# Expert stage of a transformer layer: row normalisation on GpSimd, splits made from PSUM, a shorter router

**Profile.** One profiled execution on the slowest core, in us unless ns is written; L12 is line 12 of the kernel. 1 busy time (PEld: TensorE's weight loads), 2 busy tenths in 40 slices (PEclk: granted clock), 3 DMA queues, 4 the chain that ended last, 5 costly groups with the idle time before them and its releaser, 6 DMA issues.

```text
span 2615.8 us, 36034 instructions
## 1 busy us (share of the span) xinstructions
PE 2424.2 (93%) x13182; PEld 1404.9 (54%) x13182; DVE 1695.9 (65%) x2851; ACT 1273.1 (49%) x1803; POOL 1837.8 (70%) x1350
## 2 busy tenths in 40 slices
PE   7899999999999999999999999999978888888988
PEld 4445454544445454544545454444456766666666
DVE  4666657576666657566665757566867667676765
ACT  1344444444444444444444444444446767676666
POOL 2577776868677676767777686777756666676767
PEclk7899999999999999999999999999989999999999
DMA  1000000000000000000000000001000000000000
GB/s 55 5 9 1 13 1 13 1 13 6 8 13 1 13 1 13 1 13 13 1 13 1 13 1 13 9 1 52 18 21 21 13 25 13 25 13 25 17 17 21
DMA packets 59419, 34.20 MB, mean 13 GB/s; under 512 B 4022, under 2 KB 58340, under 8 KB 58988
## 3 DMA queue, kind: packets, MB, share of 16 engines
q1 hardware_dynamic: 57452, 30.55, 4.1%
q10 hardware_dynamic: 1792, 1.36, 0.2%
HBM read 23.51 MB, written 8.39 MB: 12 GB/s over the span
## 4 chain that ended last, share of the span: by engine, by line
PE 64%; POOL 14%; issue 9%; DVE 9%; ACT 4%; POOLq 0%; DMA 0%; DVEq 0%; SPq 0%; ACTq 0%
PE ps_out L1276 17%; POOL gated_lo L578 13%; PE ps_pair L1235 6%; PE ps_pair L1258 5%; PE ps_prep L1217 4%; PE ps_pair L1264 4%; PE ps_pair L1260 4%; PE ps_pair L1262 4%; ACT probs L653 3%; DVE neg_max L885 3%; PE ps_prep L1210 3%; PE ps_sum L1288 2%; PE ps_post L1313 2%; PE ps_post L1303 2%; PE ps_prep L1212 2%
## 5 line engine op out<-in xcount | busy, mean ns | idle before, releaser
L885 DVE TENSOR_REDUCE neg_max<-ps_pair 128x2 f32<-128x1024 f32 x512 | 601.4, 1218 | 74.0 <-PE ps_pair L1235 73.9
L653 ACT ACTIVATE probs<-ps_pair 128x1024 f32<-128x1024 f32 x512 | 501.8, 1027 | 201.7 <-PE ps_pair L1264 199.7
L578 POOL TENSOR_TENSOR gated_lo<-gated,gated_hi 128x512 fp32r<-128x512 f32 x320 | 421.2, 1331 | 208.7 <-ACT gated_hi L706 168.6
L1276 PE MATMUL ps_out<-probs,v_sb 128*64 128x512 f32 x2048 | 507.6, 617 | 0.0
L561 POOL TENSOR_TENSOR probs_sum<-probs_sum,probs 128x1024 f32<-128x1024 f32 x128 | 304.7, 2381 | 205.2 <-ACT probs L653 205.2
L557 POOL TENSOR_TENSOR probs_sum<-probs 128x1024 f32<-128x1024 f32 x128 | 303.8, 2373 | 175.0 <-ACT probs L653 173.5
L564 POOL TENSOR_TENSOR probs_sum<-probs_sum,probs 128x1024 f32<-128x1024 f32 x128 | 302.9, 2366 | 18.9 <-POOL probs_sum L561 0.9
L855 DVE TENSOR_TENSOR rope_c<-ps_prep,cos_sb 128x256 f32<-128x256 f32 (+1 forms) x180 | 108.5, 603 | 268.3 <-PE ps_prep L1212 268.0
L663 ACT ACTIVATE o_t<-ps_out 128x512 f32<-128x512 f32 x128 | 76.5, 598 | 394.0 <-PE ps_out L1276 394.0
L1276 PEld LDWEIGHTS ps_out<-probs,v_sb 128*64 128x64 f32 x2048 | 127.0, 139 | 230.8 <-issue 222.3
L1258 PE MATMUL ps_pair<-q_block,k_pair 64*128 64x512 f32 x1024 | 230.5, 446 | 8.3 <-DVE neg_max L885 8.3
(11 more groups left out here) (201 smaller groups left out, 4532.2 us busy)
## 6 DMA issues: line engine op xcount, KB each, us to landing
x_in<-in_L_attn_x_dram SPq DMA_DIRECT2D x16, 256.0 KB, 3.2
x_again<-in_L_attn_x_dram SPq DMA_DIRECT2D x16, 256.0 KB, 3.5
x_after_attention<-y_t SPq DMA_DIRECT2D x16, 256.0 KB, 2.4
x_in<-x_after_attention SPq DMA_DIRECT2D x16, 256.0 KB, 2.9
xe_again<-x_after_attention SPq DMA_DIRECT2D x16, 256.0 KB, 3.2
out_dram<-out_sb SPq DMA_DIRECT2D x16, 256.0 KB, 2.3
sel_raw<-const_sel_dram SPq DMA_DIRECT2D x1, 1024.0 KB, 7.4
spread_raw<-const_spread_dram SPq DMA_DIRECT2D x1, 1024.0 KB, 7.2
```

Of the source, the lines that this page charges most:

```text
L578: nc.gpsimd.tensor_tensor(gated_lo[:, c % RING, :], gated[:, c % RING, :], gated_hi[:, c % RING, :].bitcast(F32), ALU.subtract).then_inc(g ...
L653: nc.scalar.activation(probs[:, s % 4, :, :], ps_pair[s % 2][:], ACT.Exp).then_inc(exp_done, 1)
L885: nc.vector.reduce_max(neg_max[:, group % 2, qt, pair % GP:P:HD], ps_pair[i][:], AX_X, negate=True).then_inc(max_done, 1)
L1276: last = mm(ps_out[HD * j:HD * j + HD, :], v_sb[b % 2][:, kt, kv * HD:(kv + 1) * HD], probs[:, s % 4, j, :], start=(kt == 0), stop=(kt == ...
```

**Starting point.**

- time, median of 3 runs (lowest, highest): 2615.67 us (2613.04, 2617.01)
- the profiled execution: time, span: 2617.59 us, 2615.8 us
- TensorE matmul busy: 2424.2 us, 93% of the span
- VectorE (DVE) busy: 1695.9 us, 65%
- ScalarE (ACT) busy: 1273.1 us, 49%
- GpSimd (POOL) busy: 1837.8 us, 70%
- mean granted TensorE clock: 0.965

**Reference program.**

```python
def _L0_ffn_ref(x, router_w, router_b, w1, b1, w2, b2, sw1, sb1, sw2, sb2):
    xf = x.reshape(-1, d_)
    probs = jax.nn.softmax(xf @ router_w + router_b, axis=-1)     # 64 experts
    tw, ti = jax.lax.top_k(probs, K)                              # K = 8
    tw = tw / jnp.sum(tw, axis=-1, keepdims=True)
    def body(acc, p):
        W1, B1, W2, B2, e = p
        h = jax.nn.silu(xf @ W1 + B1) @ W2 + B2                   # 32 hidden units each
        cw = jnp.sum(jnp.where(ti == e, tw, 0.0), axis=-1)
        return (acc + cw[:, None] * h, None)
    routed, _ = jax.lax.scan(body, jnp.zeros_like(xf), (w1, b1, w2, b2, jnp.arange(w1.shape[0])))
    shared = jnp.sum(jax.vmap(shared_mlp)(sw1, sb1, sw2, sb2), axis=0)   # 2 experts, 256 hidden units
    return (routed + shared).reshape(b_, s_, d_)

x = x + _layernorm(attention(_layernorm(x)))
x = x + _layernorm(_L0_ffn_ref(_layernorm(x), ...))
```

**Patch.** GpSimd normalises the rows (`norm_xe_out`), directly behind its own `rstd_of`, and no longer VectorE. ScalarE rounds the transposed rows straight from PSUM to the high part (`round_xe`); VectorE subtracts that from PSUM for the low part and makes the full copy `xe_t` that the router's product reads. The three operations that divide the exponentials by their sum are left out, since the weights are divided by the sum of the eight largest anyway. The weights of the tokens are written twice in one operation, transposed, and split in PSUM's layout behind the transpose. The result of a batch is copied with its bias by VectorE at slot 1 (`copy_ye`), before by ScalarE at slot 0. The tables of slots are moved to fit.

```diff
-    ROUTER_AT = {"stats": -8, "out": -6, "turn": -4, "split": -3, "logits": -2, "shift": -1, "exp": 0, "probs": 1,
-                 "top": 2, "match": 3, "pick": 4, "weigh": 5, "low": 6, "turn_weights": 9, "copy": 10}
-    Y_TURN, Y_STATS, Y_NORM, Y_SUM = 2, 7, 9, 11
-    ROUTE = 11
+    ROUTER_AT = {"stats": -8, "turn": -3, "split": -2, "logits": -1, "shift": 0, "exp": 1,
+                 "top": 2, "match": 3, "pick": 4, "weigh": 5, "turn_weights": 8, "copy": 9}
+    Y_TURN, Y_STATS, Y_NORM, Y_SUM = 3, 6, 10, 12
+    ROUTE = 8
...
+        def norm_xe_out(c):                      # GpSimd's program
+            pool.wait_ge(norm_rstd, c.nth(1, 1))
+            if c.has(ROUTE_PE, 1 - ROUTE_PE):
+                pool.wait_ge(prep_pe2, c.nth(ROUTE_PE, 1 - ROUTE_PE))
+            for t in range(TT):
+                last = nc.gpsimd.tensor_scalar(x_norm[:, t, :], x_in[:, t, :], mean_var[:, 2, t, 0:1], rstd[:, 2, t:t + 1],
+                                               ALU.subtract, ALU.mult)
+            last.then_inc(norm_dve, 1)
...
                 if n:
                     rstd_of(2, n, norm_stat, norm_rstd, norm_chain, n.const + 1)
+                    norm_xe_out(n)
...
-        def copy_xe(c):                          # ScalarE's program
-            act.wait_ge(prep_pe2, c.nth(ROUTE_PE, 1))
-            if c.has(2, 0):
-                act.wait_ge(split_dve, c.nth(2, 0))
-            nc.scalar.activation(xe_t[:], ps_prep[:], ACT.Copy).then_inc(xe_copied, 1)
+        def round_xe(c):
+            act.wait_ge(prep_pe2, c.nth(ROUTE_PE, 1))
+            if c.has(CHUNKS, -CHUNKS):
+                act.wait_ge(up_done, c.nth(CHUNKS, -CHUNKS))
+            nc.scalar.activation(xe_hi[c.parity][:], ps_prep[:], ACT.Copy).then_inc(xe_rounded, 1)
...
-        def norm_xe_out(c):                      # VectorE's program from here on
-            dve.wait_ge(norm_rstd, c.nth(1, 1))
-            if c.has(ROUTE_PE, 1 - ROUTE_PE):
-                dve.wait_ge(prep_pe2, c.nth(ROUTE_PE, 1 - ROUTE_PE))
-            for t in range(TT):
-                last = normalise(2, x_norm, x_in, t)
-            last.then_inc(norm_dve, 1)
-
         def split_x(c):
-            dve.wait_ge(xe_copied, c.nth(1, 1))
-            if c.has(CHUNKS, -CHUNKS):
-                dve.wait_ge(up_done, c.nth(CHUNKS, -CHUNKS))
-            nc.vector.tensor_copy(xe_hi[c.parity][:], xe_t[:]).then_inc(split_dve, 1)
-            dve.wait_ge(split_dve, c.nth(2, 1))
-            nc.vector.tensor_tensor(xe_lo[c.parity][:], xe_t[:], xe_hi[c.parity][:].bitcast(F32), ALU.subtract).then_inc(split_dve, 1)
+            dve.wait_ge(xe_rounded, c.nth(1, 1))
+            nc.vector.tensor_tensor(xe_lo[c.parity][:], ps_prep[:], xe_hi[c.parity][:].bitcast(F32), ALU.subtract).then_inc(split_dve, 1)
+            nc.vector.tensor_copy(xe_t[:], ps_prep[:]).then_inc(xe_copied, 1)
...
-        def probabilities(c):
-            dve.wait_ge(route_exp, c.nth(1, 1))
-            nc.vector.reduce_sum(small[:, 1, :], expo[:], AX_X).then_inc(route_dve, 1)
-            dve.wait_ge(route_dve, c.nth(ROUTE, 4))
-            nc.vector.reciprocal(small[:, 2, :], small[:, 1, :]).then_inc(route_dve, 1)
-            dve.wait_ge(route_dve, c.nth(ROUTE, 5))
-            nc.vector.tensor_tensor(expo[:], expo[:], per_token(2), ALU.mult).then_inc(route_dve, 1)
...
         def weigh(c):
-            dve.wait_ge(route_dve, c.nth(ROUTE, 9))
-            nc.vector.tensor_tensor(weights[:], weights[:], per_token(4), ALU.mult).then_inc(route_dve, 1)
-            dve.wait_ge(route_dve, c.nth(ROUTE, 10))
+            dve.wait_ge(route_dve, c.nth(ROUTE, 6))
             if c.has(ROUTE_PE, 0):
                 dve.wait_ge(prep_pe2, c.nth(ROUTE_PE, 0))
-            nc.vector.tensor_copy(weight_split[:, :, 0, :].bitcast(F32R), weights[:]).then_inc(weight_ready, 1)
-
-        def weigh_lo(c):
-            dve.wait_ge(weight_ready, c.nth(2, 1))
-            nc.vector.tensor_tensor(weight_split[:, :, 1, :], weights[:], weight_split[:, :, 0, :], ALU.subtract).then_inc(weight_ready, 1)
+            twice = [P, TT, 2, NE]
+            nc.vector.tensor_tensor(weight_split[:], weights[:].unsqueeze(2).to_broadcast(twice),
+                                    small[:, 4, :].unsqueeze(2).unsqueeze(3).to_broadcast(twice), ALU.mult).then_inc(weight_ready, 1)

         def copy_weights(c):
             dve.wait_ge(prep_pe2, c.nth(ROUTE_PE, 3))
             if c.has(CHUNKS, -CHUNKS):
                 dve.wait_ge(down_done, c.nth(CHUNKS, -CHUNKS))
-            nc.vector.tensor_copy(weight_t[c.parity][:], ps_prep[:]).then_inc(route_dve, 1)
+            both, low = weight_t[c.parity], slice(NE, 2 * NE)
+            nc.vector.tensor_copy(both[:], ps_prep[:]).then_inc(route_dve, 1)
+            dve.wait_ge(route_dve, c.nth(ROUTE, 7))
+            nc.vector.tensor_tensor(both[low, :], ps_prep[low, :], both[low, :].bitcast(F32), ALU.subtract).then_inc(route_dve, 1)
...
+        def copy_ye(b):                          # moved here from ScalarE's program
+            dve.wait_ge(down_done, b.nth(CHUNKS, CHUNKS))
+            if b.has(1, 0):
+                dve.wait_ge(post_pe2, b.nth(1, 0))
+            nc.vector.tensor_scalar(ye_t[:], ps_y[b.parity][:], sb2_sum[:, 0:1], None, ALU.add).then_inc(ye_copied, 1)
```

More of the change, by code:

```diff
@@ L290, in layer_program @@
     prep_pe2 = sem("prep_pe2")
+    xe_rounded = sem("xe_rounded")
     xe_copied = sem("xe_copied")
@@ L381, in lora_of @@
         return 0 if o < 8 else 1 if o < 10 else 2
-    ROUTER_AT = {"stats": -8, "out": -6, "turn": -4, "split": -3, "logits": -2, "shift": -1, "exp": 0, "probs": 1,
-                 "top": 2, "match": 3, "pick": 4, "weigh": 5, "low": 6, "turn_weights": 9, "copy": 10}
-    ROUTER_FIRST = {"stats": 0, "out": 2, "turn": 4, "split": 5, "logits": 5, "shift": 6, "exp": 7, "probs": 8,
-                    "top": 9, "match": 10, "pick": 11, "weigh": 12, "low": 13, "turn_weights": 14, "copy": 14}
-    Y_TURN, Y_STATS, Y_NORM, Y_SUM = 2, 7, 9, 11
+    ROUTER_AT = {"stats": -8, "turn": -3, "split": -2, "logits": -1, "shift": 0, "exp": 1,
+                 "top": 2, "match": 3, "pick": 4, "weigh": 5, "turn_weights": 8, "copy": 9}
+    ROUTER_FIRST = {"stats": 0, "turn": 4, "split": 5, "logits": 6, "shift": 7, "exp": 8,
+                    "top": 9, "match": 10, "pick": 11, "weigh": 12, "turn_weights": 14, "copy": 14}
+    Y_TURN, Y_STATS, Y_NORM, Y_SUM = 3, 6, 10, 12
     ROUTE_PE = 3
-    ROUTE = 11
+    ROUTE = 8
     A_BIAS, A_BIAS_SPLIT, A_W1_SPLIT, A_SPREAD_COPY, A_W2_SPLIT = 1, 2, 3, 8, 9
@@ L591, in slot @@
                     rstd_of(2, Batch(0), norm_stat, norm_rstd, norm_chain, 1)
+                    norm_xe_out(Batch(0))
                 add_probs(t)
@@ L710, in exponentials @@
             nc.scalar.activation(expo[:], logits[:], ACT.Exp).then_inc(route_exp, 1)
[L712 to L716, removed]
         def slot(b):
@@ L737, in slot @@
                 if last and r == A_TURN:
-                    copy_xe(Batch(0))
+                    round_xe(Batch(0))
                 if last and r == A_SHIFT:
@@ L757, in experts_slot @@
                     gate_hi(b.plus(1), c + LEAD - 1 - CHUNKS)
-                if not first and c == 0:
-                    copy_ye(b.plus(-1))
                 n = routed(b, c, "turn")
                 if n:
-                    copy_xe(n)
+                    round_xe(n)
                 n = routed(b, c, "exp")
@@ L813, in _ @@
         slots(experts_slot)
-        copy_ye(Batch(NB - 1))
     @block.vector
@@ L948, in shift_logits, with top @@
             nc.vector.tensor_tensor(logits[:], logits[:], per_token(0), ALU.add).then_inc(route_dve, 1)
-        def probabilities(c):
+        def top(c):
             dve.wait_ge(route_exp, c.nth(1, 1))
-            nc.vector.reduce_sum(small[:, 1, :], expo[:], AX_X).then_inc(route_dve, 1)
-            dve.wait_ge(route_dve, c.nth(ROUTE, 4))
-            nc.vector.reciprocal(small[:, 2, :], small[:, 1, :]).then_inc(route_dve, 1)
-            dve.wait_ge(route_dve, c.nth(ROUTE, 5))
-            nc.vector.tensor_tensor(expo[:], expo[:], per_token(2), ALU.mult).then_inc(route_dve, 1)
-        def top(c):
-            dve.drain()
             for t in range(TT):
@@ L964, in match @@
         def match(c):
-            dve.wait_ge(route_dve, c.nth(ROUTE, 7))
+            dve.wait_ge(route_dve, c.nth(ROUTE, 4))
             nc.vector.reduce_sum(small[:, 3, :], top8[:], AX_X)
@@ L972, in pick @@
         def pick(c):
-            dve.wait_ge(route_dve, c.nth(ROUTE, 8))
+            dve.wait_ge(route_dve, c.nth(ROUTE, 5))
             nc.vector.scalar_tensor_tensor(weights[:], chosen[:], 0.0, expo[:], ALU.is_lt, ALU.mult)
@@ L1016, in ye_sum @@
             nc.vector.tensor_tensor(out_sb[:], out_sb[:], xe_again[:], ALU.add).then_inc(out_done, 1)
-        ROUTER = [("stats", norm_xe), ("out", norm_xe_out), ("split", split_x), ("shift", shift_logits), ("probs", probabilities),
```

(15 more changed lines are left out.)

**Outcome.** The edit hardly moved the run time (+0.43%).

| | before | after |
|---|---|---|
| time, median (lowest, highest) of 5 runs | 2615.67 us (2612.52, 2619.02) | 2627.30 us (2624.85, 2629.23) |
| ratio to before, 95% interval | 1 | 1.0043 (1.0029 to 1.0057) |
| the profiled execution: time, span | 2617.59 us, 2615.8 us | 2624.85 us, 2622.7 us |
| VectorE busy | 1695.9 us | 1602.8 us |
| ScalarE busy | 1273.1 us | 1258.9 us |

The change made the kernel slower by 0.43%, though VectorE works 93 us less. The medians lie 11.6 us apart, the two traces only 6.9 us of span: the profiled execution before was 1.9 us slower than its median, the one after 2.5 us faster, the fastest of its five.

The account below looks back on a forecast made before the run. TensorE was taken to set the pace in the expert stage. Removing 7.0 us and adding 3.7 us of waits nets 3.3 us per batch, 46 us in 14 batches; with some taken off for clock, 2575 us, range 2546 to 2607.

Parts of the forecast that it names:

- where the kernel is bound: Expert stage: TensorE sets the pace; its largest wait, 3.7 us per batch, is the turn of rows for VectorE's normalisation.
- the size of GpSimd's tiles: Between remainders of chunks 16 and 17: four tiles estimated at 1.5 us in all, down product waiting about 2.1 us.
- the clock: In the 7 us behind the turn's wait: lower granted clock slows ten matmuls, about 2.0 us per batch, to be regained.
- The router's product: On TensorE: it now needs VectorE's copy, behind one weighting and one subtraction; estimated at 1.6 us of waiting.
- The 1.3 us wait behind VectorE's lateness: TensorE's wait for the Silu, once per batch, as VectorE comes late to the weighting; 1.3 us expected to go.
- The sum of the prediction: Per batch: 7.0 us off the path, 3.7 us of new waits, net 3.3 us; 46 us in 14 batches.
- The other side: GpSimd's tiles take over 1 us each, down product waits 4.7 us, clock falls; about 2633 us; slower given 0.11.

**Why the prediction was wrong.**

**The main cause of the outcome.** GpSimd normalises four tiles in one block of 3.17 us (4 x 793 ns), directly ahead of the remainder of chunk 17, at a place where it has no lead over TensorE: the remainder before the block was ready 0.05 us before the product that reads it. TensorE waits 3.82 us there in every batch, as long as it waited before for VectorE's tiles (3.73 us), and the granted clock falls behind this wait as it did behind the old one (0.51 in the 7 us behind it, before 0.56). The gain expected from the move became a new wait. With the normalisation alone put back on VectorE the kernel took 2594.43 us (ratio 0.9922, against 1.0043 for the change: 0.0121 x 2615 = 32 us); with the tiles left on GpSimd but spaced out between remainders, and their statistics and reciprocal root nine slots earlier, it took 2577.85 us (0.9864, 47 us less than the change by the same sum), with as much GpSimd work.

**Right: where the kernel is bound.** The prediction read the turn of the rows as TensorE's largest wait, 3.7 us per batch, and said that with the change GpSimd would delay the remainder of chunk 17 and the router's product would wait for VectorE's copy. Both waits came, at those lines; the only other one, for a Silu, is left over from before.

**Wrong: the size of GpSimd's tiles.** This is the step that failed. The prediction took one remainder of 512 columns (1.24 us) as the measure and put the four tiles at 1.5 us in all, hence 2.1 us of waiting. They took 3.17 us, and the wait was 3.82 us. The prediction's own mechanism gives this once the size is put right: 2.1 + (3.17 - 1.5) = 3.8 us. The 793 ns aren't contention with VectorE: they vary by 8 ns over all 60 tiles (791 to 799), and in the block at 2275 us VectorE works only 0.69 us of 3.13. The mistake was to scale by columns from another operation. In the kernel before, a two-input subtraction of 256 columns takes GpSimd 731 ns and one of 512 columns 1331 ns (means), so by that line 128 columns would be an estimated 731 - 128 x (1331 - 731) / 256 = 431 ns; the operation with two scalars per row takes almost twice that. VectorE did a tile in 333 ns when GpSimd was idle and in 1288 ns (median) mostly beside GpSimd's remainders.

**Wrong in consequence: the clock.** Behind the old wait ten matmuls started 0.43 us apart instead of 0.23; the prediction gave back these 2.0 us per batch, less a little. Since the wait stayed as long, nothing came back: the granted clock from 1940 to 2550 us is 0.94 before and after. With the tiles spread it is 1.00, and the kernel took 47 us less, 10 us more than the 37 us of waits for remainders that went in 13 batches (53 us with the change, 16 us with the tiles spread). That these 10 us are the clock's is argued, not shown; they are less than the 13 x 2.0 = 26 us that the prediction's price gives.

**Missed: what the later turn costs.** The change also moves the turn of the rows one chunk later, a term that the prediction's sum left out without a reason. While the wait was for VectorE's tiles, that helped: with the normalisation on VectorE and the later turn, the wait at the turn is 1.4 us, not 3.7. With the tiles on GpSimd it harms: TensorE now stands in front of the remainder behind the tiles and has nothing to do meanwhile, instead of turning rows while that remainder is made. The kernel before with the normalisation alone moved to GpSimd waits 2.9 us and takes 2607.37 us (0.9975), and the change with only the turn put back takes 2612.26 us (0.9987). So both the move of the normalisation and the rest of the change are gains when made alone (0.9975 and 0.9922), and together a loss (1.0043).

**The smaller terms.** The router's product was put at 1.6 us of waiting and waits 1.1 us; it wasn't what turned the result, since moving it one slot later gave 2624.62 us, with most of the 14.3 us (13 x 1.1) back as other waits. The 1.3 us wait behind VectorE's lateness was counted as gone and stayed as 0.7 us. The sum of the prediction was 7.0 - 3.7 = 3.3 us gained per batch. By TensorE's waits in 13 batches (71.8 us before, 75.7 us after) it was (75.7 - 71.8) / 13 = 0.3 us lost, and the spacing of the batches agrees roughly: 0.37 us lost in each of 13. The first batch, in which the rows of two batches are prepared, lost 3.8 us, and the next to last, in which none are, gained 1.4 us. That sums to the 7 us between the two traces. The first batch's loss isn't the move's: with the normalisation alone put back on VectorE that batch took 51.5 us, with it alone moved 46.2 us, against 46.1 before and 49.9 after.

**The other side as the prediction put it** (tiles of over 1 us each, about 2633 us) was the right mechanism with too high a threshold: 793 ns sufficed.

**What to carry to other kernels.**

An engine that runs its program in order and feeds the bottleneck just in time can be without room for a block though its busy share leaves time for it: here, with GpSimd 72% busy, 3.2 us in one piece cost what 3.2 us in four pieces, with remainders between, did not. Before work is moved to an engine, find how far ahead of its consumer that engine is at that very place, and take the price of the operation from a row of the same form on that engine; a price scaled from another operation is a guess of the order of the gain. And when a wait can't be removed, place work of the waiting engine between the two things that come late: a turn behind the tiles hid the 1.3 us of the next remainder.

**What the runs showed of the hardware that wasn't expected.**

VectorE's normalisation of one 128x128 tile in SBUF takes 333 ns at the least and 1288 ns in the median in the kernel before (first line), and that median is the length of one of GpSimd's remainders; on GpSimd the same tile takes 793 ns, always (second line, of after):

```profile
L828 DVE TENSOR_SCALAR x_norm<-x_in,mean_var,rstd x60: 333/1288/1309, 1949.7 to 2531.6; 128x128 f32<-128x128 f32 x60
...
L541 POOL TENSOR_SCALAR x_norm<-x_in,mean_var,rstd x60: 791/793/799, 1949.6 to 2537.2; 128x128 f32<-128x128 f32 x60
```

(The three numbers are the shortest, the median and the longest, in ns.) In the kernel before, at the turn of the rows around 2272 us, VectorE's first three tiles each ended 0.08 us behind the end of a remainder, and the fourth, with GpSimd idle, took 334 ns. The three remainders beside them took 3.71 us together; three with VectorE idle take 3.72 us in the kernel after (from 2278.55 us). So VectorE waited for GpSimd, and GpSimd didn't wait for VectorE. The Trainium skill says on its page "SBUF — State Buffer", section "SBUF: two separate sides", that VectorE and GpSimd share a pair of ports as an exclusive lock: of a GpSimd operation and a VectorE operation that uses the pair, the one that starts first holds it for its whole instruction, and the other blocks. The trace agrees for VectorE, whose tiles started 0.04 to 0.07 us behind the remainders; that GpSimd blocks in its turn, these rows don't show. The Trainium skill says on its page "GPSIMD Engine Reference", section "4.1 Engine selection", that a one-input operation on GpSimd runs roughly at line rate. For this small tile, with its two scalars per row, the measurement differs: 793 ns against VectorE's 333 ns. Why it is 793 ns, and how much of it is a fixed cost, no run here shows.
